# An output projection split into high and low parts, with its weights kept one layer at a time

## The chip, the cores and the metric

One core of one Trainium2 chip runs the whole program. The metric is the device time of that program in microseconds (us). The five queues of the core are named as the profile does: PE (TensorE matmuls) and PEld (its weight loads), DVE (VectorE), ACT (ScalarE), POOL (GpSimd) and SP (SyncE, which here only issues DMAs).

## The reference, cut to what matters

The input is cut into 128 sequences of 46 patches, 5888 tokens. A token embedding with a layer norm is followed by two retention layers and then by a mixture of eight experts, of which each token uses two. The change is in the retention layers, in the line that ends with `@ Wo[i]`:

```python
for i in range(L):                       # L = 2 layers, D = 256
    xn = layer_norm(x, ln1_scale[i], ln1_bias[i])
    heads = retention(xn, Wq[i], Wk[i], Wv[i], gammas)
    y = group_norm(heads, gn_scale[i], gn_bias[i], H)
    tmp = xn @ Wg[i]
    swish = tmp * jax.nn.sigmoid(tmp)
    x = swish * y @ Wo[i] + x
    xn2 = layer_norm(x, ln2_scale[i], ln2_bias[i])
    x = jax.nn.gelu(xn2 @ ffn_w1[i]) @ ffn_w2[i] + x
```

## The kernel before, in words

**Tiling and stages.** The tokens are worked in 16 blocks of 368 (8 sequences), which makes 32 items over two layers. `run` (L88) goes through the iterations n = -1 to 34. Each iteration works on several items at once, each in another stage: `STAGES` (L41) gives how many iterations late a stage is. `attend` takes item n, `mix` item n-1, `feed` item n-2. The stage `embed` makes the inputs of layer 1 and runs for n = -1 to 14; `load` brings the inputs of layer 2 from memory; `finish`, `route`, `place` and `scatter` lead layer 2 over to the experts, from n = 19 on. After the last iteration 99 tiles of 128 rows pass through the experts (L862, L882), paced by PE.

**Order.** Each engine has its own instruction stream, written out by hand in its `iteration` function, and each waits on semaphores. The order on PE is that of `group_order` (L138): q and k (L669), the embedding (L654), transposes of y (L740) and of xn2 (L677), v and g (L669), then the output projection `wo` (L760, recorded as L654, since `product` is a helper), the first two FFN pieces `ffn1` 0 and 1 (L669; the transposes of xf stand between them in layer 2), the router logits, scores (L787), two more FFN pieces, the product with v (L806), the last four FFN pieces, and the second FFN product (L707). `BANKS` (L176) gives each result its PSUM bank. `wo` has banks 1, 3 and 2, and `ffn1` 1 has bank 2 again, so it can't begin before DVE has added the third part of `wo` to the residual (L1220, `add("wo", ...)`).

**The output projection.** Its input is the gated value: ACT takes yT out of PSUM with the group norm's scale and bias (L1002), POOL multiplies it by the gate (L1708), and PE waits for both halves (L757). `product` then makes three row groups of two matmuls, 128x128 (or 128x112) by 128x256, in F32. Both layers' weights lie in `w_o` (L281), loaded by one DMA at the start (L961).

**High and low parts.** Most other products are already split: an operand is rounded to F32R (the high part, by ACT), the difference is taken by DVE or POOL (the low part), and `product_of_halves` (L657) makes three passes of F32R matmuls: high by high, low by high, high by low. L1207 (`hid_lo`) is such a subtraction on DVE, of 128x368 elements with both inputs in SBUF.

**Around the change.** ACT after L1002: high and whole xn2T (L977, L972), xf (L1011, layer 2), v (L972), tanh of g (L1028), then the gelu pieces. DVE: the sine products (L1331), in layer 1 the embedding's add and layer norm (L1220, L1167, L1171, L1369, L1373), the gates (L1381), a second measurement of the embedding (L1167, L1171), the add of `wo` (L1220). POOL: the gating (L1708), the low part of xn2T (L1682), the rotation sums (L1715), later the roots of the norms and the scatter (L1742).

Of the kernel before, what the change touches and what calls it, by code (L numbers as in the profile page):

```python
# [7 lines left out]
ALU = mybir.AluOpType  # L8
ACT = mybir.ActivationFunctionType
F32 = mybir.dt.float32  # L10
# [4 lines left out]
P = 128  # L15
# [37 lines left out]
RAW = 1024  # L53

# [138 lines left out]
def build(nc, x_d, w_tok_d, w_att_d, w_f1_d, w_f2_d, w_rt_d, w_gu_d, w_dn_d, fm_d, tm_d, rope_d, decay_d, sq_d, small_d, out_d):  # L193
# [4 lines left out]
    with ExitStack() as ctx:  # L198
# [3 lines left out]
        def sem(name):  # L202
            return ctx.enter_context(nc.semaphore(name))
# [51 lines left out]

        one = ctx.enter_context(ExitStack())
        def buf(name, shape, dt=F32):
            return sb(name, shape, dt, one)
# [22 lines left out]
        w_o = buf("w_o", [P, LAYERS, DC, D])  # L281
# [71 lines left out]
        early_normed = sem("early_normed")  # L353
        xfT_padded = sem("xfT_padded")
# [3 lines left out]
        w_o_in = sem("w_o_in")  # L358
# [4 lines left out]
        def event(name, stage, per=1, unit=1):  # L363
            return Event(sem(name), stage, per, unit)
# [11 lines left out]
        lo_ready = {"xnT": event("xnT_lo", "turn", DC), "xn2T": event("xn2T_lo", "feed", DC)}  # L376
        lo_ready["hid"] = event("hid_lo", "feed", FC)
        hi_ready = {"xnT": event("xnT_hi", "turn", DC), "xn2T": event("xn2T_hi", "feed", DC), "hid": event("hid_hi", "feed", FC)}
# [23 lines left out]
        dn_in = [sem(f"dn_in{e}") for e in range(EXPERTS)]  # L402
# [78 lines left out]
        def _(sp):  # L481
# [20 lines left out]
            def iteration(it):  # L502
# [80 lines left out]
                if it.n == -1:  # L583
                    pad()
                if it.n == ITEMS + 1:
                    w.at(lo_ready["xn2T"], DC)
                    apart()
                    load_expert(3)
# [5 lines left out]
            def load_expert(e):  # L594

                sp.dma_start(w_e_raw[:, e, GU:2 * GU], w_gu_d[:, e].rearrange("p c n -> p (c n)")).then_inc(raw_gu_in[e], 16)
                sp.dma_start(w_e_raw[:, e, 2 * GU:2 * GU + DN], w_dn_d[:, e].rearrange("p c n -> p (c n)")).then_inc(dn_in[e], 16)
# [30 lines left out]
        def _(pe):  # L628
# [3 lines left out]
            def iteration(it):  # L632
# [8 lines left out]
                if it.n == 1:  # L641
                    pe.wait_ge(w_o_in, 16)
# [9 lines left out]
                def product(out, pairs):  # L652
                    for n, (a, b) in enumerate(pairs):
                        last = pe.matmul(out, a, b, start=n == 0, stop=n == len(pairs) - 1)  # L654
                    return last
# [99 lines left out]
                if it.has("mix"):  # L755
                    l = it.layer("mix")
                    w.at(gated, DC)  # L757
                    for j, m in enumerate(ROWS):
                        bk, done = start(("wo", j))
                        product(bk[0:m, 0:D], [(yT[:, c, j * P:j * P + m], w_o[:, l, c]) for c in range(DC)]).then_inc(done, 1)  # L760
# [177 lines left out]
        def _(act):  # L938
# [22 lines left out]
            act.dma_start(w_o[:], w_att_d[:, :, 4]).then_inc(w_o_in, 16)  # L961

            def iteration(it):
# [40 lines left out]
                if it.has("feed"):  # L1004
                    leave_normed("feed", "xn2T", xn2T, 2, [("hi", 0), ("whole", 0), ("hi", 1), ("whole", 1)])
                if it.n == ITEMS + 1:
                    split_experts(0, 1)
# [34 lines left out]
                if it.n == 0:  # L1042
                    for q in range(4, 6):
                        early_hi_part(q)
                gelu(0)
# [29 lines left out]
                if it.has("turn"):  # L1075
                    leave_normed("turn", "xnT", xnT, 0, [("hi", 0), ("hi", 1), ("whole", 0), ("whole", 1)])
                if it.n == ITEMS + 1:
                    split_experts(3, 5)

# [48 lines left out]
        def _(dve):  # L1128
# [24 lines left out]
            def iteration(it):  # L1153
# [149 lines left out]
                if it.n == BLOCKS:  # L1303
                    dve.memset(xfT[:, :, BLOCK:3 * P], 0.0).then_inc(xfT_padded, 1)
                    dve.wait_ge(xfT_padded, 1)
# [69 lines left out]
                if it.n == 1:  # L1375
                    dve.wait_ge(weights_split, 4)
                if it.has("attend"):
                    for c in range(DC):
                        w.next(tanh_ready)
                        bk, free = full(w, ("g", c))  # L1380
                        dve.scalar_tensor_tensor(gate[it.parity("attend")][:, c], th[:, c], 1.0, bk[:, 0:BLOCK], ALU.add, ALU.mult).then_inc(free, 1)  # L1381
# [34 lines left out]
                if it.has("embed"):  # L1416
                    w.next(roots["embed1"])
                    lower("embed2", 3).then_inc(xn_lowered["embed"].sem, 1)
                    last = normalise(hb, x_in[it.parity("embed")], "embed2")
                    if it.n == -1:  # L1420
                        last.then_inc(early_normed, 1)
                        dve.wait_ge(early_normed, 1)
# [29 lines left out]
                if it.has("feed"):  # L1452
                    add("ffn2", mid2, mid2, 2)
                    left(w, ("ffn2", 2))
                if it.n == BLOCKS + 1:
                    split_weights(8)
                    split_weights(9)
# [184 lines left out]
        def _(pool):  # L1642
# [108 lines left out]
            for e in range(EXPERTS):  # L1751

                pool.wait_ge(dn_in[e], 16)
                pool.sem_inc(dn_ready, 1)
# [107 lines left out]
```

## Time and profile before

| | |
|---|---|
| median of 3 runs | 1878.31 us (1878.24 to 1885.6) |
| the profiled execution, its own time | 1878.29 us |
| its span, first to last instruction | 1876.5 us |
| mean granted TensorE clock | 0.967 of full speed |
| busy share of the span | PE 94%, PEld 87%, DVE 64%, POOL 51%, ACT 47% |

The span is 1.8 us shorter than the execution's own time, which is that of the median. Times in the timeline count from the span's start. A row of the timeline merges equal instructions that follow each other: start, length, engine, line, operation, tiles written and read, shape, count, and in brackets the idle time before it and what ended it.

### The profile page before, as it was taken

The page shows a single profiled execution, that of the slowest core. Times are in us where ns is not written, and L with a number is a line of the kernel's source. Part 1 is how long each engine was busy: PE and PEld are TensorE (multiplying, and loading weights), DVE is VectorE, ACT ScalarE, POOL GpSimd, SP SyncE. Part 2 cuts the span into 40 slices and gives each one's busy share as a digit, 9 for nine tenths or more (in the row PEclk, how much of TensorE's full clock was granted, in tenths as well). Part 3 has the DMA queues.
Part 4 walks back from the last instruction along what each step waited for, and adds up shares of the span by engine and source line. Part 5 has one row for each costly group of instructions (what it writes and reads, how often), then busy time and mean ns, then how long its engine had stood idle before and what let it go on. Part 6 is the DMA issues. An engine that isn't in the chain of part 4 may idle for free.

```text
span 1876.5 us, 49919 instructions
## 1 busy us (share of the span) xinstructions
PE 1770.3 (94%) x18254; PEld 1624.2 (87%) x18255; DVE 1192.8 (64%) x3314; ACT 887.4 (47%) x1850; POOL 948.1 (51%) x996
## 2 busy tenths in 40 slices
PE   5799999999999998999999999988699999999996
PEld 4699889999999998999999999988588888888885
DVE  5757666756766657677778777777664444444442
ACT  3355445545555554656665666656322222222221
POOL 4444443344543454578877777765463333333333
PEclk8799999999999999999999999998799999999998
DMA  6111111122120121112222212215543333333332
GB/s 213 50 66 66 58 50 50 50 70 70 59 73 34 47 76 64 42 63 71 79 72 67 75 59 83 73 53 188 189 92 51 51 51 51 51 51 51 52 52 32
DMA packets 85155, 131.18 MB, mean 70 GB/s; under 512 B 10608, under 2 KB 67056, under 8 KB 83952
## 3 DMA queue, kind: packets, MB, share of 16 engines
q1 hardware_dynamic: 64464, 98.44, 16.0%
q0 software_dynamic: 19248, 26.56, 8.3%
q10 hardware_dynamic: 1264, 3.67, 0.5%
q8 instruction: 128, 2.10, 0.5%
q14 instruction: 51, 0.42, 0.1%
HBM read 58.79 MB, written 45.71 MB: 56 GB/s over the span
## 4 chain that ended last, share of the span: by engine, by line
PE 78%; DVE 10%; ACT 4%; issue 3%; POOL 2%; DMA 2%; SPq 0%; POOLq 0%; DVEq 0%; ACTq 0%
PE ps L669 22%; PE ps L862 15%; PE ps L707 13%; PE ps L882 9%; PE ps L654 8%; PE ps L806 3%; PE ps L869 2%; DVE hb L1373 2%; PE ps L787 2%; PE ps L677 2%; DVE stat_embed L1167 2%; PE ps L848 1%; DVE hb L1369 1%; DVE x_mid L1220 1%; ACT xfT L972 1%
## 5 line engine op out<-in xcount | busy, mean ns | idle before, releaser
L862 PE MATMUL ps<-w_e,e_inT 128*128 x1188 | 316.4, 416 | 7.0 <-DVE w_e L1499 4.8
L669 PE MATMUL ps<-xn2T,w_f 128*128 128x368 f32 x1536 | 304.0, 347 | 9.1 <-POOL xn2T L1682 3.1
L707 PE MATMUL ps<-w_f,hid 128*128 128x256 f32 (+1 forms) x2304 | 287.6, 282 | 3.5 <-ACT hid L977 3.4
L707 PEld LDWEIGHTS ps<-w_f,hid 128*128 128x128 f32 (+1 forms) x2304 | 277.9, 184 | 6.2 <-ACT hid L977 6.2
L669 PEld LDWEIGHTS ps<-xn2T,w_f 128*128 128x128 f32 x1536 | 264.3, 193 | 20.4 <-DVE x_mid L1220 6.7
L862 PEld LDWEIGHTS ps<-w_e,e_inT 128*128 128x128 f32 x1188 | 226.6, 191 | 58.3 <-issue 7.6
L1207 DVE TENSOR_TENSOR hid<-hid_whole,hid 128x368 fp32r<-128x368 f32 x256 | 145.4, 570 | 135.1 <-ACT hid_whole L972 134.8
L669 PE MATMUL ps<-xnT,w_att 128*128 128x368 f32 x1152 | 222.8, 349 | 6.8 <-DVE w_f L1202 4.4
L1583 DVE SCALAR_TENSOR_TENSOR e_hid<-ps,e_gate,e_act 128x512 f32<-128x512 f32 x99 | 74.3, 751 | 223.1 <-PE ps L862 222.8
L669 PEld LDWEIGHTS ps<-xnT,w_att 128*128 128x128 f32 x1152 | 206.9, 197 | 9.5 <-DVE w_f L1202 4.6
L1766 POOL DMA_INDIRECT out<-e_out,index x99 | 155.6, 1572 | 105.4 <-POOL index L1762 57.4
L977 ACT ACTIVATE hid<-ps 128x368 fp32r<-128x368 f32 x256 | 122.9, 480 | 165.1 <-PE ps L669 161.9
L1682 POOL TENSOR_TENSOR xnT<-xnT_whole,xnT 128x368 fp32r<-128x368 f32 x64 | 56.9, 909 | 277.1 <-ACT xnT_whole L972 277.1
L882 PE MATMUL ps<-w_e,e_hidT 128*128 x792 | 187.6, 380 | 2.3 <-DVE running L1486 1.4
L1689 POOL TENSOR_TENSOR qkr<-qk,rope 128x368 f32<-128x368 f32 x128 | 125.0, 1002 | 69.8 <-ACT qk L972 69.6
L882 PEld LDWEIGHTS ps<-w_e,e_hidT 128*128 128x128 f32 x792 | 142.7, 190 | 18.4 <-issue 3.1
L1331 DVE TENSOR_TENSOR swapped_qk<-swapped_qk,rope 128x736 f32<-128x736 f32 x64 | 71.2, 1118 | 120.9 <-DMA swapped_qk<-qk 120.9
L1762 POOL COPY index<-token_of 128x1 int32 (+1 forms) x99 | 28.8, 291 | 218.9 <-DMA out<-e_out,index 166.0
L972 ACT ACTIVATE hid_whole<-ps 128x368 f32<-128x368 f32 x256 | 123.1, 481 | 0.3 <-DVE hid L1207 0.3
L1715 POOL TENSOR_TENSOR qkr<-qkr,swapped_qk 128x368 f32<-128x368 f32 x128 | 122.3, 985 | 1.4 <-DVE swapped_qk L1331 1.4
L972 ACT ACTIVATE qk<-ps 128x368 f32<-128x368 f32 x128 | 58.1, 477 | 131.4 <-PE ps L669 130.9
L1742 POOL DMA_INDIRECT expert_rows<-resid_xf,pos_i x96 | 100.6, 1047 | 29.8 <-issue 27.1
(199 smaller groups left out, 3177.2 us busy)
## 6 DMA issues: line engine op xcount, KB each, us to landing
swapped_qk<-qk SPq DMA_DIRECT2D x128, 184.0 KB, 2.2
e_in<-expert_rows SPq DMA_DIRECT2D x99, 132.5 KB, 2.1
patches<-in_x SPq DMA_DIRECT2D x16, 736.0 KB, 4.2
w_e<-in_w_gu SPq DMA_DIRECT2D x8, 1024.0 KB, 7.6
embedded<-hb SPq DMA_DIRECT2D x16, 256.0 KB, 2.2
between_layers<-x_mid SPq DMA_DIRECT2D x16, 256.0 KB, 2.2
x_in<-between_layers SPq DMA_DIRECT2D x16, 256.0 KB, 2.7
hb<-embedded SPq DMA_DIRECT2D x16, 256.0 KB
```

What stands on the lines that cost most here:

```text
L654: last = pe.matmul(out, a, b, start=n == 0, stop=n == len(pairs) - 1)
L669: last = pe.matmul(out, a, b, start=k == c == 0, stop=k == 2 and c == n - 1)
L707: return pe.matmul(out[0:m, 0:D], hid[:, z, f, j * P:j * P + m], w_f2[:, x, f], start=k == f == 0, stop=k == 2 and f == FC - 1)
L862: last = pe.matmul(ps[:, 1 + 2 * n + u, :], e_inT[u][:, x, c], w_e[:, bass.ds(e, 1), at:at + EFF].rearrange("p a n -> p (a n)"), start=k = ...
L882: last = pe.matmul(ps[:, 7, 0:D], e_hidT[u][:, f], w_e_raw[:, bass.ds(e, 1), at:at + D].rearrange("p a n -> p (a n)"), start=f == 0, stop= ...
L972: act.activation(out, bk[0:rows, 0:cols], func, **kw).then_inc(free, 1)
L977: act.activation(out, by_seq(bk[:, 0:BLOCK]) if key[0] == "xnT" else bk[:, 0:BLOCK], func, **kw).then_inc(hi_ready["hid" if key[0] == "ffn ...
L1207: dve.tensor_tensor(hid[:, 1, f], hid_whole[:, f % 3], hid[:, 0, f].bitcast(F32), ALU.subtract).then_inc(lo_ready["hid"].sem, 1)
L1689: signal("attend", pool.tensor_tensor(qkr[:, n].rearrange("p (q t) -> p q t", t=SEQ), qk[:, n].rearrange("p (q t) -> p q t", t=SEQ), cosin ...
L1715: pool.tensor_tensor(qkr[:, n], qkr[:, n], swapped_qk[:, n], ALU.add).then_inc(rotated.sem, 1)
L1742: pool.indirect_dma_start(rows_d, bass.IndirectOffsetOnAxis(pos_i[0:m, n:n + 1], 0), xf[it.parity("scatter")][0:m, j], None).then_inc(scat ...
L1766: pool.indirect_dma_start(out_d, bass.IndirectOffsetOnAxis(index[u][:], 0), e_out[u][:], None, compute_op=ALU.add).then_inc(e_added[u].sem ...
```

## The change

The output projection is made in three F32R passes by `product_of_halves` in place of one F32 product. For this ACT writes the high part of each half of the gated yT (`yT2[:, 0, c]`), waiting for POOL's gating of that half, and DVE writes the low part (`yT2[:, 1, c]`), waiting for ACT. PE waits for the high parts, and in the third pass of the first row group for the low parts; its wait for `gated` goes. `w_o` holds the high and low part of one layer at a time. The raw weights come by a DMA of half the size at the start, and those of layer 2 by a second DMA on SP at n = 2; they are split by ACT and DVE at n = 0 and n = 16, and PE waits for the split at the start of n = 1 and n = 17. The two new buffers lie outside the phases' shared memory; the scratch that the program sets aside for dynamic DMAs is halved to 8192 bytes. Eight semaphores of the experts' down weights become two, each for four experts.

```diff
+SCRATCH = 8192
...
+        w_o_raw = sb("w_o_raw", [P, DC, D])
+        yT2 = sb("yT2", [P, 2, DC, BLOCK], F32R)
...
-        w_o = buf("w_o", [P, LAYERS, DC, D])
+        w_o = buf("w_o", [P, 2, DC, D], F32R)
...
@@ sync, iteration
+                if it.n == 2:
+                    sp.wait_ge(w_o_split, 1)
+                    sp.dma_start(w_o_raw[:], w_att_d[:, 1, 4]).then_inc(w_o_in, 16)
...
@@ sync, load_expert
-                sp.dma_start(w_e_raw[:, e, 2 * GU:2 * GU + DN], w_dn_d[:, e].rearrange("p c n -> p (c n)")).then_inc(dn_in[e], 16)
+                sp.dma_start(w_e_raw[:, e, 2 * GU:2 * GU + DN], w_dn_d[:, e].rearrange("p c n -> p (c n)")).then_inc(dn_in[e // 4], 16)
...
@@ tensor, iteration
-                if it.n == 1:
-                    pe.wait_ge(w_o_in, 16)
+                for n, layers in ((1, 1), (BLOCKS + 1, 2)):
+                    if it.n == n:
+                        pe.wait_ge(w_o_split, layers)
...
                 if it.has("mix"):
-                    l = it.layer("mix")
-                    w.at(gated, DC)
                     for j, m in enumerate(ROWS):
                         bk, done = start(("wo", j))
-                        product(bk[0:m, 0:D], [(yT[:, c, j * P:j * P + m], w_o[:, l, c]) for c in range(DC)]).then_inc(done, 1)
+                        product_of_halves(bk[0:m, 0:D], [([w_o[:, k, c] for k in range(2)], [yT2[:, k, c, j * P:j * P + m] for k in range(2)])
+                                                         for c in range(DC)], None if j else "yT", swapped=True).then_inc(done, 1)
...
@@ scalar: start, then iteration (after leave_normed of "feed")
-            act.dma_start(w_o[:], w_att_d[:, :, 4]).then_inc(w_o_in, 16)
+            act.dma_start(w_o_raw[:], w_att_d[:, 0, 4]).then_inc(w_o_in, 16)
...
+                if it.has("mix"):
+                    for c in range(DC):
+                        w.at(gated, c + 1)
+                        act.activation(yT2[:, 0, c], yT[:, c], ACT.Copy).then_inc(hi_ready["yT"].sem, 1)
...
@@ scalar: before gelu(0), and at the end of the iteration
                     for q in range(4, 6):
                         early_hi_part(q)
+                    w_o_hi_part(1)
...
+                if it.n == BLOCKS:
+                    full(w, ("wo", 2))
+                    w_o_hi_part(2)
...
+            def w_o_hi_part(layers):
+
+                act.wait_ge(w_o_in, 16 * layers)
+                act.activation(w_o[:, 0], w_o_raw[:], ACT.Copy).then_inc(w_o_hi, 1)
...
@@ vector: ahead of the gates (L1381), and at the end of the iteration
+                if it.has("mix"):
+                    for c in range(DC):
+                        w.at(hi_ready["yT"], c + 1)
+                        dve.tensor_tensor(yT2[:, 1, c], yT[:, c], yT2[:, 0, c].bitcast(F32), ALU.subtract).then_inc(lo_ready["yT"].sem, 1)
                 if it.has("attend"):
                     for c in range(DC):
                         w.next(tanh_ready)
...
+                for n, layers in ((0, 1), (BLOCKS, 2)):
+                    if it.n == n:
+                        dve.wait_ge(w_o_hi, layers)
+                        dve.tensor_tensor(w_o[:, 1], w_o_raw[:], w_o[:, 0].bitcast(F32), ALU.subtract).then_inc(w_o_split, 1)
...
@@ gpsimd
-                pool.wait_ge(dn_in[e], 16)
+                pool.wait_ge(dn_in[e // 4], 16 * 4)
...
@@ kernel
-    nc = _bacc.Bacc("TRN2", target_bir_lowering=False, num_devices=1)
+    nc = _bacc.Bacc("TRN2", target_bir_lowering=False, num_devices=1, dynamic_dma_scratch_size=SCRATCH)
```

## Rows read from the trace of the kernel before

**Rows 1.** The page's busy time, share and count of each engine.
```profile
PE 1770.3 (94%) x18254; PEld 1624.2 (87%) x18255; DVE 1192.8 (64%) x3314; ACT 887.4 (47%) x1850; POOL 948.1 (51%) x996
```

**Rows 2.** The page's chain that ended last, by engine.
```profile
PE 78%; DVE 10%; ACT 4%; issue 3%; POOL 2%; DMA 2%; SPq 0%; POOLq 0%; DVEq 0%; ACTq 0%
```

**Rows 3.** The line L654: durations in ns, min/median/max, first and last start.
```profile
L654 PE MATMUL ps<-w_o,gates_yT x384: 377/379/796, 75.6 to 1270.0; 128*128 128x256 f32 x128, 128*112 128x256 f32 x64
```

**Rows 4.** Timeline of PE, iterations 7 and 8 (layer 1).
```profile
307.89 3.11 PE L669 MATMUL ps<-w_att,xnT 128*128 128x256 f32 x24
310.85 2.25 PE L669 MATMUL ps<-xnT,w_att 128*128 128x368 f32 x12
312.93 2.75 PE L654 MATMUL ps<-w_o,gates_yT 128*128 128x256 f32 x12
315.33 2.71 PE L669 MATMUL ps<-xn2T,w_f 128*128 128x368 f32 x12
...
356.38 1.28 PE L669 MATMUL ps<-xn2T,w_f 128*128 128x368 f32 x6 [0.38 <-DVE x_mid L1220]
```

**Rows 5.** Timeline of the other engines around `wo`, iteration 7.
```profile
309.88 2.10 POOL L1708 TENSOR_TENSOR gates_yT<-gates_yT 128x368 f32<-128x368 f32 x2
310.03 3.36 DVE L1373 SCALAR_TENSOR_TENSOR hb<-hb,rstd_embed,tm 128x256 f32<-128x256 f32 x3
310.30 0.69 ACT L972 ACTIVATE xn2T_whole<-ps,fm 128x368 f32<-128x368 f32 x1
...
311.94 2.27 POOL L1682 TENSOR_TENSOR xn2T<-xn2T_whole,xn2T 128x368 fp32r<-128x368 f32 x2
...
313.31 0.97 DVE L1381 SCALAR_TENSOR_TENSOR gates_yT<-th,ps 128x368 f32<-128x368 f32 x2
...
314.17 3.77 POOL L1715 TENSOR_TENSOR qkr<-qkr,swapped_qk 128x368 f32<-128x368 f32 x4
...
315.64 1.05 DVE L1220 TENSOR_TENSOR x_mid<-ps,x_in 128x256 f32<-128x256 f32 x3
```

**Rows 6.** The chain that ended last, in iteration 7: start, us, what.
```profile
315.73 0.98 DVE x_mid L1220 x3
```

**Rows 7.** Three lines of DVE: durations in ns, min/median/max.
```profile
L1207 DVE TENSOR_TENSOR hid<-hid_whole,hid x256: 505/542/1132, 114.2 to 1313.1; 128x368 fp32r<-128x368 f32 x128
...
L1373 DVE SCALAR_TENSOR_TENSOR hb<-hb,rstd_embed,tm x48: 479/1193/1204, 19.9 to 589.3; 128x256 f32<-128x256 f32 x32, 112x256 f32<-112x256 f32 x16
...
L1381 DVE SCALAR_TENSOR_TENSOR gates_yT<-th,ps x64: 522/528/540, 47.3 to 1234.9; 128x368 f32<-128x368 f32 x64
```

**Rows 8.** Timeline around `wo`, iteration 26 (layer 2).
```profile
1038.05 1.77 DVE L1331 TENSOR_TENSOR swapped_qk<-swapped_qk,rope 128x736 f32<-128x736 f32 x1
...
1039.18 2.77 PE L654 MATMUL ps<-w_o,gates_yT 128*128 128x256 f32 x12
...
1040.61 0.83 ACT L1028 ACTIVATE th<-ps 128x368 f32<-128x368 f32 x2
...
1041.53 3.77 POOL L1715 TENSOR_TENSOR qkr<-qkr,swapped_qk 128x368 f32<-128x368 f32 x4
...
1043.37 1.25 PE L669 MATMUL ps<-xn2T,w_f 128*128 128x368 f32 x6
...
1044.58 1.13 DVE L1207 TENSOR_TENSOR hid<-hid_whole,hid 128x368 fp32r<-128x368 f32 x1
```

**Rows 9.** Timeline where iteration 1 begins, and where iteration 16 ends.
```profile
58.32 5.81 PE L669 MATMUL ps<-xnT,w_att 128*128 128x368 f32 x24 [0.23 <-ACT xnT L977]
...
59.06 1.29 DVE L1254 TENSOR_TENSOR y<-ps,groot 128x512 f32<-128x512 f32 x2
...
687.08 0.42 DVE L1220 TENSOR_TENSOR x_mid<-ps,x_mid 112x256 f32<-112x256 f32 x1 [1.17 <-PE ps L707]
```

**Rows 10.** Timeline of PE at a gap; busy times behind it (clock: the third number from the end).
```profile
242.12 0.28 PE L806 MATMUL ps<-v,pt 46*46 46x32 f32 x1 [2.36 <-issue]
...
242.00:245.40 3.40, 3.28 (x11) 3.21 (x12) 0.00 (x0) 1.42 (x4) 0.00 (x0) 0.50 0.02 5
```

More of the change, by code:

```diff
@@ L352, in build @@
         early_hi = sem("early_hi")
-        early_normed = sem("early_normed")
-        xfT_padded = sem("xfT_padded")
+        settled = sem("settled")
         early_split = [sem(f"early_split{q}") for q in range(2)]
@@ L357, in build @@
         half_split = sem("half_split")
-        w_o_in = sem("w_o_in")
+        w_o_in, w_o_hi, w_o_split = sem("w_o_in"), sem("w_o_hi"), sem("w_o_split")
         cleared = sem("cleared")
@@ L376, in build @@
         lo_ready = {"xnT": event("xnT_lo", "turn", DC), "xn2T": event("xn2T_lo", "feed", DC)}
+        lo_ready["yT"] = event("yT_lo", "mix", DC)
         lo_ready["hid"] = event("hid_lo", "feed", FC)
-        hi_ready = {"xnT": event("xnT_hi", "turn", DC), "xn2T": event("xn2T_hi", "feed", DC), "hid": event("hid_hi", "feed", FC)}
+        hi_ready = {"xnT": event("xnT_hi", "turn", DC), "xn2T": event("xn2T_hi", "feed", DC), "hid": event("hid_hi", "feed", FC), "yT": event("yT_hi", "mix", DC)}
         rotated = event("rotated", "attend", 4)
@@ L401, in build @@
         last_counted, last_placed = sem("last_counted"), sem("last_placed")
-        dn_in = [sem(f"dn_in{e}") for e in range(EXPERTS)]
+        dn_in = [sem(f"dn_in{k}") for k in range(2)]
         dn_ready = sem("dn_ready")
@@ L1303, in iteration @@
                 if it.n == BLOCKS:
-                    dve.memset(xfT[:, :, BLOCK:3 * P], 0.0).then_inc(xfT_padded, 1)
-                    dve.wait_ge(xfT_padded, 1)
+                    dve.memset(xfT[:, :, BLOCK:3 * P], 0.0).then_inc(settled, 1)
+                    dve.wait_ge(settled, 2)
                 if it.has("finish"):
@@ L1420, in iteration @@
                     if it.n == -1:
-                        last.then_inc(early_normed, 1)
-                        dve.wait_ge(early_normed, 1)
+                        last.then_inc(settled, 1)
+                        dve.wait_ge(settled, 1)
                 hid_lo(7)
```

## The prediction

> **What bounds the kernel now.** I read the page's busy shares first, then its chain, then the timeline of two steady iterations. PE is busy 94% of the span and DVE 64% [rows 1], and PE holds 78% of the chain, DVE 10% [rows 2]. So a shorter matmul group pays only where no other engine sets PE's next start. That is not so behind the output projection (`wo`). In layer 1 PE goes from v to g to `wo` to the FFN pieces without a gap, and then stops for 0.38 us until DVE has added the third part of `wo` [rows 4]. DVE is the late one there: it works without a pause from the embedding's norm through the gates and a second measurement to that add, which ends at 316.69, and `ffn1` 1 starts at 316.75 [rows 5]. The chain that ended last runs through just this add [rows 6]. Of iterations 2 to 14, all but 5, 8 and 13 show the same distances to 0.02 us, and these three have DVE no earlier. The slot where the change puts two more DVE subtractions is thus on the path.
>
> **The part that gains.** The old product is 384 records, 12 per iteration, two for each F32 matmul [rows 3]. From its start at 312.93 to the next group's at 315.33 are 2.40 us, 0.200 us a record [rows 4]. F32R matmuls of the same 256 columns take 310.85 - 307.89 = 2.96 us for 24, or 0.123 each [rows 4]. The new product has 3 row groups x 3 passes x 2 halves = 18 of them: 2.22 us. The gain is 0.18 us per iteration, 32 x 0.18 = 6 us, 0.3% of the time; with all operands early that is all there is to win.
>
> **The part that costs, layer 1.** Two high parts on ACT: 128x368 copies, about 0.83 us for the two, as the two tanh of that size [rows 8]. xn2T leaves at 310.99 and the gating ends at 311.98 [rows 5], so the second is done by 312.5, before PE comes. Queued behind them on ACT are v and the tanh of g; they slip by about 0.9 us, and the gates then wait for the low parts anyway. I cost ACT at nothing here; DVE's lateness covers it.
>
> Two low parts on DVE: DVE comes free at 313.39, 0.46 us into `wo` [rows 5]. The nearest row for a subtraction of this size and both inputs in SBUF is L1207: 0.54 us in the median but 1.13 at most [rows 7]. The 1.13 us belong to those that run while POOL adds two SBUF tensors: one such runs at 1044.58 inside POOL's L1715 [rows 8], and all 14 that lie inside L1715 took 0.88 to 1.13. L1373 shows it too: 0.48 alone, 1.19 in the median, because POOL works beside it nearly always, while L1381, with one input in PSUM, is never over 0.54 [rows 7]. In our slot POOL goes from L1682 straight into L1715 until 317.94 [rows 5]. So I take 1.13 each, not 0.54: 2.2 us, and the low parts are ready at 315.6. PE has done 4 of 18 matmuls by 313.4, does one at the first low part and then waits. The 13 left take 1.6 us, so `wo` ends near 317.2 instead of 315.33. DVE goes on with the gates, the measurement (2.25 us as before) and the add: `ffn1` 1 moves from 316.75 to 319.0, by 2.2 us. PE's own way, 317.2 + 1.2 for `ffn1` 0, is shorter, so DVE sets it. Behind this PE has no gap in the iteration that could give the time back. Iterations 1 to 14: 14 x 2.2 = 31 us. With unslowed subtractions it would be 14 x 1.08 = 15.
>
> **Layer 2.** The embedding's norm is gone, but the sine product ends at 1039.82 (itself slowed by POOL's gating), 0.64 us into `wo` [rows 8]. POOL is again busy, until 1045.30. Two low parts at 1.13: 1042.1; 13 matmuls more: 1043.7, where `ffn1` 0 began at 1041.60, so everything behind moves by 2.0 us (`ffn1` 1 from 1043.37 [rows 8]). On ACT the copies and the wait for the gating now stand ahead of xf, v and the tanh, which ended at 1041.44 [rows 8]; they end near 1043, and the add of `wo` near 1044.6, just within the moved start. Ten iterations (21 to 28, 30, 31) and iteration 18 have this distance: 11 x 2.0 = 22. In 19, 20 and 29 the sine product is early and the late gating and ACT's queue set it: 3 x 1.3 = 4. Iteration 16, where DVE comes 2.0 us late from splitting weights, I put at 3. Iterations 15 and 17, with an idle DVE, gain 0.1 each. Iteration 32 runs without `attend`; 0.5.
>
> **Once only.** The wait for `w_o_split` stops PE at the start of iteration 1 until DVE has finished iteration 0 and one 128x512 subtraction. PE began at 58.32 and DVE ended at 60.35 [rows 9]; with some 0.7 to 1.1 us more that is 3 us. At the start of iteration 17 it is the last add, 687.50 [rows 9], plus 0.7 us: 1.4. What stands behind the wait is PE's whole queue. SP's new DMA at n = 2 stands ahead of nothing that is waited for then. The eight down-weight semaphores made two delay only a count that the experts need much later: nothing. The halved DMA scratch: nothing between 0 and the rival below.
>
> Sum without the clock: 31 + 3 + 22 + 4 + 0.5 - 0.2 + 4.4 = 65 us.
>
> **The clock.** PE will stand still for about 2.1 of 2.3 us in each `wo`. Behind a gap of 2.36 us that ended at 242.12 the granted clock was at half, 1.2 GHz, for the stretch to 245.40 [rows 10]; 11 PE records took 3.3 us there, where 12 matmuls of 368 columns take 2.25 at the full clock, 2.4 GHz [rows 4]. So a fall costs 1.2 to 1.3 us. Not every gap brings one: it is 0 to 31 falls, 0 to 40 us. I take ten, 13 us, since the gaps to come are near 2.36 us but broken by one matmul. Total 1878.3 + 65 + 13 = 1956. The profiled execution's own time, 1878.29, is the median, so nothing is to be carried over.
>
> **A rule against a row.** Rows: the slowed subtraction takes 1.13 us [rows 7, 8]. The Trainium skill, "SBUF — State Buffer", "Who interferes with whom", says that a DVE instruction with two SBUF inputs contends with a GpSimd one that reads SBUF, and that whoever issues first has the shared port for its whole instruction while "the other fully blocks". By that rule my choice of 1.13 over 0.54 is right in kind, but each low part would wait out a whole POOL instruction.
>
> **Rivals.** (a) The subtractions run at 0.54 us. For it: the median of L1207 [rows 7]. Against: POOL's unbroken work in the slot. Layer 1 gives 15, layer 2 about 14 x 1.3 = 18, the rest 5, no fall of the clock: 38 us, 1916. (b) DVE is held for the whole of a POOL instruction (3.77 / 4 = 0.94 us [rows 5]) before each low part: 0.94 + 0.54 = 1.48, or 0.7 us more for the two; 28 x 0.7 = 20 us, and with the clock falling in most iterations 20 more: 1990. This is the case of the page's rule above. Against it: L1207 under L1715 never took over 1.13. (c) Not slower: the low parts are done before PE has made the first four matmuls. The point from which it decides is DVE free 2.2 us earlier than now, at 311.2 in iteration 7, as in iterations 15 and 17. Then only the gain of 6 us is left, less 4 for the two starts: 1876. For it speaks only that DVE is busy 64%; against it, that it is busy without a break there [rows 5]. (d) The halved scratch makes POOL wait for each indirect DMA to land. A store of the experts' rows is then some 3.8 us instead of 1.3 from the next, six per iteration: about 12 us in each of 16 iterations, over 2050. Nothing in the trace shows such a want. (e) F32R here is no faster than F32: 18 x 0.2 = 3.6, a further 1.4 us in each iteration, 2000; L669 and L707 speak against it.
>
> **How the numbers follow.** Forecast (65 us and some falls) 0.60; (a) 0.22; (b) 0.10; (c) 0.04; (d) and (e) 0.02 each. The range takes in (a) and the unknown number of falls up to nearly (b): 1912 to 1985; what is left out is 0.12 or so. A measurement of this kernel tells apart about 0.5%. Faster by over that needs more than (c) gives: 0.01. Same: 0.04. Slower: 0.95.
>
> **What the changed profile would show.** Right: two DVE subtractions into yT2 of 1.0 to 1.2 us each just ahead of L1381 in both layers; PE stopped inside `wo` with "<-DVE yT2" twice per iteration; the idle before `ffn1` 1 grown in layer 1; iterations of layer 1 of 41.5 us instead of 39.3; the 18 matmuls at 0.12 us each where they run. Wrong: subtractions of 0.54 us (a); a `wo` of 2.2 us without stops (c); POOL idle between its L1742 (d). The sum fails most easily in the clock and in whether later gaps on PE absorb a part of the 2 us.

## The result: 1952.5 us against 1880.1

| | before | after |
|---|---|---|
| median of 4 runs | 1880.08 us (1878.24 to 1885.6) | 1952.49 us (1951.22 to 1956.47) |
| profiled execution: time, span | 1878.29, 1876.5 us | 1952.91, 1951.1 us |
| start of the span to iteration 1's `wo` | 75.6 us | 78.4 us |
| iterations 1 to 15, from `wo` to `wo` | 587.0 us | 613.2 us |
| iterations 16 to 31, likewise | 603.2 us | 648.0 us |
| the rest | 610.7 us | 611.5 us |

The 4 runs of the kernel before are the 3 on record above and one more. The changed kernel is slower: ratio 1.0384, 95% interval 1.0356 to 1.0412. Of 74.6 us of span, 71.0 are lost between the first `wo` and the last, 1.7 us per iteration in layer 1 and 2.8 in layer 2. The page's busy shares answer to [rows 1]:

```profile
PE 1791.3 (92%) x18446; PEld 1641.3 (84%) x18447; DVE 1249.5 (64%) x3380; ACT 914.3 (47%) x1916; POOL 972.5 (50%) x996
```

and its chain that ended last, by engine, to [rows 2]:

```profile
PE 66%; DVE 16%; ACT 5%; issue 5%; POOL 4%; DMA 4%; SPq 1%; POOLq 0%; DVEq 0%; ACTq 0%
```

No engine's share says why it is slower: DVE is at 64% before and after. The chain does, with DVE's part up from 10% to 16%. The waits of PE say where (who waits for whom, us, times, the longest):

```profile
PE ps L677 <- DVE yT L1400: 31.2, 45, 2.1
...
PE ps L813 <- issue: 11.6, 16, 2.0
...
PE ps L677 <- ACT yT L1016: 10.3, 17, 5.2
...
PE ps L677 <- DVE x_mid L1240: 7.2, 15, 0.8
```

L1400 is the new subtraction, L1016 the new copy, and L1240 the add of `wo`, L1220 before. The stops at "issue", which no other engine ends as far as the profile shows, were in no term of the prediction's sum. The wait for the copies was in part there before: PE waited 7.2 us for POOL's gating.

**Layer 1.** Timeline of the changed kernel, iteration 7, around `wo`, which answers to [rows 4, 5] (start, us, engine and line, what, in brackets the idle time before it and what ended it):

```profile
319.01 3.35 DVE L1393 SCALAR_TENSOR_TENSOR hb<-hb,rstd_embed,tm 128x256 f32<-128x256 f32 x3
...
320.92 3.19 POOL L1710 TENSOR_TENSOR xn2T<-xn2T_whole,xn2T 128x368 fp32r<-128x368 f32 x2
320.99 0.51 ACT L1016 ACTIVATE yT<-gates_yT 128x368 fp32r<-128x368 f32 x1 [0.61 <-POOL gates_yT L1736]
...
321.91 0.63 PE L677 MATMUL ps<-w_o,yT 128*128 128x256 f32 x4
322.29 0.98 DVE L1400 TENSOR_TENSOR yT<-gates_yT,yT 128x368 fp32r<-128x368 f32 x2
...
322.87 2.26 PE L677 MATMUL ps<-w_o,yT 128*128 128x256 f32 x14 [0.33 <-DVE yT L1400]
...
323.19 0.97 DVE L1405 SCALAR_TENSOR_TENSOR gates_yT<-th,ps 128x368 f32<-128x368 f32 x2
...
325.53 1.06 DVE L1240 TENSOR_TENSOR x_mid<-ps,x_in 128x256 f32<-128x256 f32 x3
...
326.64 1.27 PE L677 MATMUL ps<-xn2T,w_f 128*128 128x368 f32 x6 [0.50 <-DVE x_mid L1240]
```

The two subtractions take 0.98 us together (0.53 each, with an overlap on record), not 2.2. PE stops once in `wo`, for 0.33 us, and `ffn1` 1 begins 326.64 - 321.91 = 4.73 us behind `wo`, against 3.82 before (iteration 7: 316.75 - 312.93, the first of them in [rows 4]). So 0.9 us are lost there per iteration, not 2.2. POOL's splits of xn2T beside them took 3.19 us for two, where the same two took 2.27 [rows 5]. But iteration 7 as a whole, from `wo` to `wo`, is 2.5 us longer than before (41.8 us for 39.3), and 8, 9, 11 and 12 by 2.2 to 2.5. Further on in each of them PE stops for 1.0 to 1.3 us with no releaser on record, where before it did not; experiment 11 takes these stops up.

**Layer 2.** The same view of iteration 24:

```profile
1011.37 1.77 DVE L1351 TENSOR_TENSOR swapped_qk<-swapped_qk,rope 128x736 f32<-128x736 f32 x1
...
1012.50 0.28 PE L677 MATMUL ps<-w_o,yT 128*128 128x256 f32 x1
...
1012.96 0.62 PE L677 MATMUL ps<-w_o,yT 128*128 128x256 f32 x3 [0.18 <-ACT yT L1016]
1013.07 2.53 DVE L1400 TENSOR_TENSOR yT<-gates_yT,yT 128x368 fp32r<-128x368 f32 x2
...
1014.42 0.39 PE L677 MATMUL ps<-w_o,yT 128*128 128x256 f32 x1 [0.84 <-DVE yT L1400]
...
1015.24 0.83 ACT L1039 ACTIVATE th<-ps 128x368 f32<-128x368 f32 x2
1015.65 1.81 PE L677 MATMUL ps<-w_o,yT 128*128 128x256 f32 x13 [0.84 <-DVE yT L1400]
...
1018.87 1.26 PE L677 MATMUL ps<-xn2T,w_f 128*128 128x368 f32 x6
```

Here the picture is the forecast one: four matmuls, a stop, one, a stop, thirteen. A subtraction takes 1.30 us (the two overlap on record, so the pair is 2.53), and `ffn1` 1 begins 6.37 us behind `wo` instead of 4.19 [rows 8]. Iteration 24 is one of the two mildest, though. Of iterations 21 to 31 only 24 and 27 keep the full clock here. In the nine others a stretch of half clock (1.2 GHz) begins 2.7 to 4.9 us behind `wo`'s start, after its stops, and `ffn1` 1 comes at 7.6 to 8.3 us. The thirteen matmuls, 1.81 us above, take in iteration 23:

```profile
974.38 3.14 PE L677 MATMUL ps<-w_o,yT 128*128 128x256 f32 x13 [0.84 <-DVE yT L1400]
```

All 64 subtractions, by duration in ns:

```profile
L1400 DVE TENSOR_TENSOR yT<-gates_yT,yT x64: 526/1295/1380, 80.1 to 1341.9; 128x368 fp32r<-128x368 f32 x64
```

### The profile page after: what moved, and what is told of

Its sections match the earlier page's. It is cut to its first block, busy times and chain, and to the rows that moved or that the text cites. A ratio compares the mean times of both kernels' runs of the same rounds, so it can differ in the third digit from the quotient of the medians.

```text
span 1951.1 us, 50438 instructions
## 1 busy us (share of the span) xinstructions
PE 1791.3 (92%) x18446; PEld 1641.3 (84%) x18447; DVE 1249.5 (64%) x3380; ACT 914.3 (47%) x1916; POOL 972.5 (50%) x996
## 3 DMA queue, kind: packets, MB, share of 16 engines
q1 hardware_dynamic: 64608, 98.70, 15.6%
## 4 chain that ended last, share of the span: by engine, by line
PE 66%; DVE 16%; ACT 5%; issue 5%; POOL 4%; DMA 4%; SPq 1%; POOLq 0%; DVEq 0%; ACTq 0%
PE ps L677 18%; PE ps L869 14%; PE ps L715 12%; PE ps L889 9%; PE ps L662 5%; PE ps L813 3%; DVE yT L1400 2%; PE ps L876 2%; PE ps L794 2%; DVE hb L1393 2%; DVE stat_embed L1187 2%; DVE swapped_qk L1351 1%; POOL qkr L1717 1%; DMA swapped_qk<-qk 1%; PE ps L855 1%
## 5 line engine op out<-in xcount | busy, mean ns | idle before, releaser
L677 PE MATMUL ps<-xn2T,w_f 128*128 128x368 f32 x1536 | 299.1, 345 | 16.7 <-DVE x_mid L1240 6.9
L677 PE MATMUL ps<-xnT,w_att 128*128 128x368 f32 x1152 | 223.3, 349 | 10.7 <-DVE w_f L1222 4.4
L1227 DVE TENSOR_TENSOR hid<-hid_whole,hid 128x368 fp32r<-128x368 f32 x256 | 137.2, 537 | 140.0 <-ACT hid_whole L979 139.9
L1710 POOL TENSOR_TENSOR xnT<-xnT_whole,xnT 128x368 fp32r<-128x368 f32 x64 | 57.5, 920 | 283.9 <-ACT xnT_whole L979 283.9
L677 PE MATMUL ps<-w_o,yT 128*128 128x256 f32 (+1 forms) x576 | 108.9, 330 | 42.5 <-DVE yT L1400 31.2
L677 PEld LDWEIGHTS ps<-w_o,yT 128*128 128x128 f32 (+1 forms) x576 | 89.0, 216 | 59.8 <-DVE yT L1400 44.3
L1743 POOL TENSOR_TENSOR qkr<-qkr,swapped_qk 128x368 f32<-128x368 f32 x128 | 127.8, 1027 | 0.9 <-DVE swapped_qk L1351 0.9
```

The costliest lines, as they stand in the source:

```text
L677: last = pe.matmul(out, a, b, start=k == c == 0, stop=k == 2 and c == n - 1)
L1227: dve.tensor_tensor(hid[:, 1, f], hid_whole[:, f % 3], hid[:, 0, f].bitcast(F32), ALU.subtract).then_inc(lo_ready["hid"].sem, 1)
L1743: pool.tensor_tensor(qkr[:, n], qkr[:, n], swapped_qk[:, n], ALU.add).then_inc(rotated.sem, 1)
```

## The experiments

Each is timed against the kernel before on the same chip, whose runs gave 1879.9, 1879.4 and 1880.3 us in the three groups. "The change" in what follows is the changed kernel. The edits are shortened; `...` stands for what is left out. Experiments 2, 3 and 5 leave the low parts' share out of the product.

**1. The side edits alone**, on the kernel before.

```diff
+SCRATCH = 8192
-dn_in = [sem(f"dn_in{e}") for e in range(EXPERTS)]
+dn_in = [sem(f"dn_in{k}") for k in range(2)]
-    num_devices=1)
+    num_devices=1, dynamic_dma_scratch_size=SCRATCH)
```

> The kernel before with only the side parts of the change: the DMA scratch halved to 8192 bytes and the down weights' semaphores grouped by four. Main theory (the subtractions on DVE and PE's wait for them make the loss): no change, 1876 to 1884 us. Rival (the halved scratch makes POOL wait between indirect DMAs): over 1900 us, and the idle before the expert rows' stores (0.3 us each before) grows.

1877.97 us, ratio 0.9989 (0.9976 to 1.0001). The halved scratch and the joined semaphores cost nothing; rival (d) falls. The change also makes one semaphore (`settled`) of two that DVE signals to itself, which the diff above does not show; it is not in this run, but it is in 9.

**2. No low parts of yT.** All 18 matmuls stay.

```diff
-    for c in range(DC): dve.tensor_tensor(yT2[:, 1, c], ...)
+    w.at(hi_ready["yT"], DC)   # PE, ahead of wo
-    [yT2[:, k, c, j * P:j * P + m] for k in range(2)] ... None if j else "yT"
+    [yT2[:, 0, c, j * P:j * P + m] for k in range(2)] ... None
```

> The changed kernel without the two subtractions of yT's low part on DVE; the third pass of the output product reads the high part again (so the low part's share of the product is left out and the high part's counted twice), still 18 matmuls. Main theory: nearly all of the loss goes: 1877 us, which is 1880 less 6 for the faster matmuls plus 3 to 4 for the two starts. Second theory (PE's gaps with no releaser grew because PE has more instructions to fetch, 18 matmuls for 6): the gaps stay at some 22 us where they were 10, and with the clock's falls behind them it is 1890 to 1900.

1901.24 us, ratio 1.0123 (1.0107 to 1.0140). Neither theory holds: it is 24 us over the main one, and the stops without a releaser, which the second kept at 22 us, are down to 9.3. The low parts carry 51 of the 72 us; 21 stand without them. Timeline of PE, iteration 7:

```profile
310.80 2.28 PE L677 MATMUL ps<-w_o,yT 128*128 128x256 f32 x18
...
315.24 0.93 PE L677 MATMUL ps<-xn2T,w_f 128*128 128x368 f32 x4 [1.14 <-DVE x_mid L1241]
```

`wo` itself is faster, 2.12 us from its first matmul to the next group's, 0.118 each, against 2.40: rival (e) falls. But what it wins is idle ahead of `ffn1` 1, and more with it: DVE's gates wait for the tanh, which waits on ACT behind the copies (experiment 9).

**3. Twelve matmuls.** As 2, and the third pass is left out.

```diff
-    product_of_halves(...)
+    for n, (k, c) in enumerate(...):  # k in 2, c in 2
+        pe.matmul(bk[0:m, 0:D], yT2[:, 0, c, ...], w_o[:, k, c], ...)
```

> As the run without the low part, but with 12 matmuls: the third pass is left out altogether (the product misses yT's low part). Main theory: 6 x 0.12 x 32 = 23 us under the run with 18: 1854 us. Second theory: PE's gaps with no releaser fall as well, and the distance to the run with 18 is over 30 us.

1909.55 us, ratio 1.0156 (1.0137 to 1.0174): slower than 2, with a third of `wo` removed, where both theories had it at least 23 us faster. Timeline of PE, iteration 7:

```profile
320.56 1.58 PE L768 MATMUL ps<-w_o,yT 128*128 128x256 f32 x12
...
324.99 1.27 PE L677 MATMUL ps<-xn2T,w_f 128*128 128x368 f32 x6 [1.85 <-DVE x_mid L1242]
```

`ffn1` 1 starts 4.43 us behind `wo`, as in 2 (4.44), and the stop ahead of it has grown from 1.14 to 1.85 us. So PE's work is not on the path there at all. What differs besides is the clock: in iterations 1 to 31 it is at half for 126 us, against 36 in 2. The profile of 3 is of its slowest execution, but all four have a lower mean granted clock (0.949 to 0.959) than all four of 2 (0.969 to 0.971). That the wider stop brings this about is the likely reading; no run shows it by itself. The span and the mean granted clock of the two profiles, 2 first:

```profile
core 0: 1897.0 us, clock 0.971
```

```profile
core 0: 1914.5 us, clock 0.949
```

**4. The old product beside the new split.** F32 `wo`, both parts of yT made and not read, PE waiting for the low ones ahead of `wo`.

```diff
+    ACT: yT2[:, 0, c] = copy(yT[:, c]);  DVE: yT2[:, 1, c] = yT[:, c] - yT2[:, 0, c]
-    w.at(gated, DC)
+    w.at(lo_ready["yT"], DC)
```

> The kernel before, with its F32 output product and its weights, but with the high parts made by ACT and the low parts by DVE in the same places as in the change; PE waits for the low parts ahead of the product and uses neither. Main theory: DVE's place in the order makes the loss whatever PE multiplies. In layer 1 ffn1 1 moves by 0.9 to 1.3 us per iteration (14 iterations, 15 us), in layer 2 the whole product of 2.4 us stands behind the low parts, 3.1 us into it (15 iterations, 46 us): 1935 to 1950 us. Second theory: PE has no more instructions than before, so its gaps with no releaser stay at about 10 us.

1968.54 us, ratio 1.0473 (1.0455 to 1.0490), slower than expected. PE's wait for the low parts, 31.2 us in the change, has grown, since it has no first passes to run meanwhile:

```profile
PE ps L656 <- DVE yT L1386: 74.7, 32, 8.2
```

The change, which lets its high passes run first and has the shorter product, is 16 us better.

**5. The low parts made, but nobody waits for them.** As 2, with DVE's subtractions kept.

> The changed kernel with both subtractions still on DVE, but the third pass reads the high part again, so PE never waits for them (the low part is computed and left out of the product). Theory Q (DVE's queue ahead of the add of wo is the cost, PE's wait inside wo is not): in layer 1 ffn1 1 stays at 4.7 us behind wo's start, as in the change, and only the place of the idle time moves; in layer 2 it comes at 5.3 us in place of 6.4 and more; 1925 to 1938 us. Theory W (the wait inside the product is the cost): as the run without subtractions, 1901 us.

1915.22 us, ratio 1.0194 (1.0160 to 1.0227), 14 over 2 and 37 under the change. This cuts the cost of the low parts in two: what they take out of DVE's queue is 14 us, and PE's wait inside `wo`, with what it brings behind it, is 37. The time is under the range of theory Q and over that of W. In layer 1 `ffn1` 1 stands at 4.73 us as in the change, so the wait inside `wo` adds nothing to that place. Still, from `wo` 1 to `wo` 16 this run is 12.2 us shorter than the change (601.0 and 613.2): it has fewer stops without a releaser and less half clock. Timeline of DVE and PE in layer 2, iteration 24:

```profile
994.15 2.56 DVE L1401 TENSOR_TENSOR yT<-gates_yT,yT 128x368 fp32r<-128x368 f32 x2
...
998.86 1.27 PE L677 MATMUL ps<-xn2T,w_f 128*128 128x368 f32 x6 [0.79 <-DVE x_mid L1241]
```

The subtractions are as slow as in the change, and `ffn1` 1 still comes at 4.82 us, not 6.37. They lie under the time in which DVE would have waited for ACT's tanh anyway.

**6. The subtractions behind the gates.** One run.

```diff
     gates: th, bk -> gate[...]
+    low parts of yT (moved here from ahead of the gates)
```

> The changed kernel with the two subtractions behind the two gates on DVE. If how long a subtraction takes hangs on what POOL does at that moment, they take 1.1 to 1.3 us each in both layers; if in layer 1 they took 0.53 us because DVE came straight from its three slowed embedding instructions, they are slowed in layer 1 now, and ffn1 1 there moves from 4.7 to some 6.7 us behind wo's start. In layer 2 they end near 6.2 us and not 3.1: 3 us more per iteration. Together 2000 to 2030 us; 1990 if layer 1 stays unslowed.

2043.89 us. Later low parts hold PE longer, and the clock is at half for 182 us of iterations 1 to 31. In layer 1 the same two instructions, against POOL's other operations, took other times:

```profile
334.79 1.96 DVE L1405 TENSOR_TENSOR yT<-gates_yT,yT 128x368 fp32r<-128x368 f32 x2
```

0.98 us in the change, 1.96 here (0.73 and 1.30, overlapping). The expectation's second explanation, by the three slowed embedding instructions ahead of them, fits all rows: in the change the 28 subtractions of iterations 1 to 14, which stand right behind these, took 0.53 us; iteration 15, the first without an embedding, took 1.32 each, and here, with the gates between, they are slow too. Which POOL instruction runs does not decide it: iteration 1 of the change has 0.53 us beside L1743, and layer 2 has 1.30 beside L1710. Why the one ahead matters is not shown.

**7. `ffn1` 0 ahead of `wo`**, so that PE has work while the parts are made.

```diff
+    yield "feed", ("ffn1", 0)
     for j in range(3):
         yield "mix", ("wo", j)
-    yield "feed", ("ffn1", 0)
```

> The changed kernel with ffn1 0 ahead of wo on PE. Theory Q: layer 1 does not gain, since the add of wo still ends at 4.7 us and ffn1 1 waits for it; layer 2 gains 0.9 us in 14 iterations, 13 us: 1936 to 1942 us. Theory W: each iteration gains up to 1.1 us, 1918 us.

1945.92 us, ratio 1.0343 (1.0312 to 1.0374). Only 7 us come back, less than either theory gave. PE waits 45.3 us for POOL's low part of xn2T, 3.1 in the change; `ffn1` 0 needs it, and it is itself late.

**8. `wo` behind `ffn1` 1 and the logits**, its add behind the second low part of `hid`.

```diff
     yield "route", ("logits", 0)
+    for j in range(3):
+        yield "mix", ("wo", j)
```

> The changed kernel with wo behind ffn1 1 and the logits on PE, and its add behind the second subtraction of hid on DVE. Nothing then waits for the add early. Theory Q and W alike: the losses in both layers go, PE keeps the 0.2 us of the faster product, and the starts cost 4: 1876 to 1890 us. If DVE's later masks become the wait in front of the product with v, 0.4 us per iteration more: up to 1900 us.

1939.68 us, ratio 1.0304 (1.0263 to 1.0345), 50 us above what was expected. PE's wait for the low parts of yT is down from 31.2 us to 3.6. Timeline of PE, one iteration of layer 1:

```profile
321.56 1.45 PE L677 MATMUL ps<-xn2T,w_f 128*128 128x368 f32 x7 [1.23 <-POOL xn2T L1710]
...
325.88 1.36 PE L794 MATMUL ps<-qkr 32*46 32x46 f32 x122 [0.74 <-POOL qkr L1743]
```

The first line stands ahead of `wo`, the second behind it. PE waits 44.4 us for xn2T and 13.9 for qkr over the execution. In 7 and in 8 the pinch has gone from DVE to POOL: moving `wo` away from the late low parts puts PE's next wait on POOL's results. That these come late because of the same subtractions is likely, but not shown.

**9. ACT's copies**, on the kernel before with the change's side edits: the buffer `yT2`, the halved scratch, the down weights' two semaphores and `settled`.

```diff
+    w.at(gated, c + 1)
+    act.activation(yT2[:, 0, c], yT[:, c], ACT.Copy)
```

> The kernel before with its F32 output product, and only the two high-part copies on ACT added in the change's place (nothing reads them). The prediction costed ACT's queue at nothing; against it stands the run without low parts, where the gates on DVE began 0.6 us later. If ACT's queue is that cost: the gates move from 0.38 to 0.97 us behind wo's start in layer 1 and from 1.9 to 2.8 in layer 2, ffn1 1 by 0.6 us in both, 28 iterations, 17 us and some falls of the clock: 1895 to 1903 us. If the prediction's nothing holds: 1880 us.

1893.74 us, ratio 1.0064 (1.0041 to 1.0087). Timeline of ACT, PE and DVE, iteration 7:

```profile
314.04 0.51 ACT L1011 ACTIVATE yT<-gates_yT 128x368 fp32r<-128x368 f32 x1 [0.61 <-POOL gates_yT L1714]
...
314.95 2.75 PE L656 MATMUL ps<-w_o,gates_yT 128*128 128x256 f32 x12
...
315.92 0.98 DVE L1387 SCALAR_TENSOR_TENSOR gates_yT<-th,ps 128x368 f32<-128x368 f32 x2 [0.50 <-ACT th L1034]
...
319.38 1.27 PE L671 MATMUL ps<-xn2T,w_f 128*128 128x368 f32 x6 [0.67 <-DVE x_mid L1226]
```

Two copies that nobody reads cost 13 us, a little under the range. Of the side edits, the scratch and the down weights' semaphores cost nothing by experiment 1. The loss is not one of clock: in iterations 1 to 31 it is at half for 31.5 us, less than the 44.2 before. The gates, 0.38 us behind the start of `wo` before, are at 0.97, and `ffn1` 1 at 4.43 instead of 3.82; in layer 2 at 5.3 instead of 4.19.

**10. One subtraction of 736 columns for two of 368.**

```diff
-    for c in range(DC):
-        w.at(hi_ready["yT"], c + 1)
-        dve.tensor_tensor(yT2[:, 1, c], yT[:, c], ...).then_inc(lo_ready["yT"].sem, 1)
+    w.at(hi_ready["yT"], DC)
+    dve.tensor_tensor(yT2[:, 1], yT, ...).then_inc(lo_ready["yT"].sem, DC)
```

> The changed kernel with the two subtractions joined to one of 736 columns. If a slowed subtraction loses a fixed amount (0.76 us: 1.30 for 0.54), one instruction loses it once: 1.8 us in layer 2 in place of 2.6, as the sine product of that size takes 1.77, and layer 2 gains 0.7 us in 12 iterations: 1940 us. If the loss goes with the columns, it takes 2.5 us and the time is that of the change or, since the first low part comes later, 3 us more. Layer 1 stays as it is in both.

1928.39 us, ratio 1.0263 (1.0233 to 1.0294): 24 us better than the change, the largest gain of any edit to it that leaves nothing out. Timeline in layer 2, iteration 24:

```profile
998.84 1.69 DVE L1399 TENSOR_TENSOR yT<-gates_yT,yT 128x736 fp32r<-128x736 f32 x1
...
1000.58 1.92 PE L677 MATMUL ps<-w_o,yT 128*128 128x256 f32 x14 [1.23 <-DVE yT L1399]
```

The same work takes 1.69 us where two took 2.53. In layer 1 it took 0.91. What POOL costs is thus 1.69 - 0.91 = 0.78 us for the one of 736 columns, and 1.30 - 0.53 = 0.77 for each one of 368: it goes by the instruction, not by the column. That is the first case of the expectation, with more gained than it said (1928 and not 1940 us). The time at half clock in iterations 1 to 31 falls from 72 us to 38.

**11. The changed kernel once more.**

> The changed kernel once more, for a second profile. If the 22 us of PE's gaps with no releaser in iterations 1 to 31 belong to the change's instruction stream, they come back in the same iterations at the same size; if they vary between executions, another sum (the other kernels show 8 to 23 us).

1948.26 us. This was for the stops of PE that no other engine ends ("issue"). In iterations 1 to 31 they sum to 10.0 us before, 22.1 in the change and 20.6 in this second execution of it. Timeline of PE, iteration 5, first and second execution:

```profile
241.60 1.26 PE L794 MATMUL ps<-qkr 32*46 32x46 f32 x111
...
243.94 0.33 PE L794 MATMUL ps<-qkr 32*46 32x46 f32 x17 [1.07 <-issue]
```

```profile
239.34 1.26 PE L794 MATMUL ps<-qkr 32*46 32x46 f32 x111
...
241.96 0.33 PE L794 MATMUL ps<-qkr 32*46 32x46 f32 x17 [1.35 <-issue]
```

Both stop behind the same matmul, the 111th of the scores. The sum comes back and so do many of the places: iterations 7 to 11 have a stop of 0.9 to 2.0 us in both executions. Others do not: of 27 and 23 stops, one of 1.26 us in iteration 6 is in the second execution alone, and iteration 29 has 1.16 us and 0.28. So the stops belong in part to PE's stream of instructions, but not all are fixed. They do not follow the number of matmuls in their sum: experiment 2, with the same 18 in `wo`, has 9.3 us of them, 3 has 10.2, 4 has 12.1, 5 has 15.6, 6 has 10.3, 7 has 22.9, 8 has 17.5, 9 has 10.7, and 10 has 19.6. One pattern is clear, though. In iterations 7 to 12 no kernel with 6 or 12 matmuls in `wo` stops without a releaser (before, 1, 3, 4, 9 and 12), and every kernel with 18 does, for 3.1 to 8.9 us (the change twice, 2, 5, 6, 7, 8 and 10). That suggests that they have to do with the longer stream of PE. What makes them is open.

**12. The add of `wo` ahead of the second measurement**, on the kernel before: the try at something faster.

```diff
+    add("wo", mid, x_in[...]); measure("mix", ...)
     measure("embed", hb, "embed2", ...)
-    add("wo", mid, x_in[...]); measure("mix", ...)
```

> The kernel before, with the add of wo and its measurement moved ahead of the second measurement of the embedding on DVE; nothing else. If that add is what ffn1 1 waits for in layer 1, the 0.38 us stall goes and ffn1 1 comes at 3.6 us behind wo's start in place of 3.8: 14 x 0.2 to 0.25 = 3 us, 1876 to 1877 us. If the stall goes but the embedding's later root costs it elsewhere: 1880 us or more.

1878.13 us, ratio 0.9991 (0.9979 to 1.0004): the same. `ffn1` 1 comes 3.60 us behind `wo` in place of 3.82, and in place of that loss stands, in iteration 7 of this kernel:

```profile
316.08 1.41 PE L787 MATMUL ps<-qkr 32*46 32x46 f32 x128 [0.28 <-POOL qkr L1715]
```

The scores begin 5.06 us behind `wo` as before (5.07): the next late engine, POOL, set the same time. No kernel tried beats the one before.

## Why the forecast held, and where its steps did not

The forecast was 1956 us. The mechanism was the one that came: low parts on a DVE without slack, PE stopped inside `wo`, the clock falling behind the stops. But the sum of 65 + 13 meets 72 partly by luck: errors of both signs cancel.

| step | forecast, us | measured, us |
|---|---|---|
| the two starts | 4.4 | 2.9 + 1.2 |
| layer 1, queue of DVE | 31 | 14 x 0.9 = 13 |
| layer 2: 21 to 28, 30, 31, and 18 | 22 | 10 x 2.2 = 22, and 1.0 |
| layer 2: 19, 20, 29 | 4 | 0.5 + 1.1 + 2.2 = 3.8 |
| iteration 16, besides the start of 17 | 3 | 40.85 - 34.97 - 1.2 = 4.6 |
| clock | 13 | (71.9 - 44.2) of half clock: 11 |
| stops without a releaser | 0 | 22.1 - 10.0 = 12 |

The right-hand column sums to 72 of 74.6 us of span; the forecast's 0.5 for iteration 32 and 0.2 of gain are not in the table. The 0.9 and 2.2 us are shifts of `ffn1` 1 without a fall of the clock, and the lines of 18 to 20 are differences of whole iterations. Iteration 18 loses only 1.0 us, since PE's old wait of 1.67 us for POOL went; 29 has the same stops in `wo` as 24, and not those of 19 and 20. It is an account and not a measurement of each: a stop and a fall of the clock lie in the same microseconds, as in iteration 16, which holds 6.8 of the 27.7 us of half clock. For the clock, 1.3 us lost per 3.4 us stretch at half rate [rows 10] makes 27.7 x 1.3 / 3.4 = 11.

- **What bounds.** The stop of 0.38 us that the prediction gives to layer 1 [rows 4] is that of iteration 8, one of its three exceptions. In the common iteration it was 0.22: `ffn1` 1 comes at 3.82 us, and at 3.60 where DVE is early (experiment 12). The reading that DVE is the late one stands.
- **The gain** (0.18 us per iteration): F32R ran at 0.118, so the product is 0.28 us shorter. It does not show in the time: without its low parts the changed kernel still stops 1.14 us in experiment 2, and with six matmuls fewer the stop only grows in 3. The prediction let it act only where DVE is idle, in iterations 15 and 17; in the change even these begin `ffn1` 1 later, at 3.91 and 3.88 us for 3.60.
- **1.13 us for a subtraction, layer 1.** This step failed: 0.53 us. The rows had shown what POOL's L1715 does to a DVE instruction, and in this slot DVE meets POOL's L1682 behind L1373, where L1682 is the one that gives way (3.19 us instead of 2.27). PE stops once in `wo`, not twice, and iterations 2 and 4, with no other stops, are 40.4 and 40.5 us long. Iterations 7, 8, 9, 11 and 12 are 41.7 to 42.0 us, near the 41.5 that the prediction expected, but by luck: the stops without a releaser fill the place of the cost that did not come. Rival (a)'s price for a subtraction was right here, in half the kernel.
- **1.13 us, layer 2.** Mis-sized: 1.30, over the 1.13 and 1.20 that were the dearest in the rows of before [rows 7]. What the price is made of stands below.
- **"I cost ACT at nothing here; DVE's lateness covers it."** This step failed. Experiment 9 prices the copies at 13 us by themselves. The tanh slips behind the copies and v, the gates wait for the tanh, and the cover was only 0.4 us deep. In the change this is not added in full: the gates stand behind the subtractions too, and the two delays overlap (in layer 2 wholly: `ffn1` 1 at 4.82 us in 2 and in 5).
- **The starts, and iteration 16.** The starts came as forecast. Timeline of PE, the first matmuls of iterations 1 and 17:

```profile
60.66 1.60 PE L677 MATMUL ps<-xnT,w_att 128*128 128x368 f32 x4 [2.91 <-DVE w_o L1482]
...
721.57 1.68 PE L677 MATMUL ps<-xnT,w_att 128*128 128x368 f32 x8 [1.24 <-DVE w_o L1482]
```

- **The clock.** Right in size, and its ten falls were a choice: 27.7 us more of half clock are eight stretches of 3.4 us. The place was right too in layer 2, behind the two stops of `wo`. It is the term that swings most: half clock for 31.5 us (experiment 9) to 182 (6).
- **The stops without a releaser.** Absent from the sum, 12 us. They filled most of what layer 1's over-estimate (31 for 13) had left.

**Who waits for whom.** The pairs of POOL and DVE instructions, taken singly, show what a subtraction costs. First iteration 24, then iteration 7, then the kernel before at the 1.13 us of [rows 8]:

```profile
1012.33 1.64 POOL L1710 TENSOR_TENSOR xn2T<-xn2T_whole,xn2T 128x368 fp32r<-128x368 f32 x1
1013.07 1.30 DVE L1400 TENSOR_TENSOR yT<-gates_yT,yT 128x368 fp32r<-128x368 f32 x1
1013.93 1.26 POOL L1710 TENSOR_TENSOR xn2T<-xn2T_whole,xn2T 128x368 fp32r<-128x368 f32 x1
1014.29 1.30 DVE L1400 TENSOR_TENSOR yT<-gates_yT,yT 128x368 fp32r<-128x368 f32 x1
```

```profile
322.04 2.07 POOL L1710 TENSOR_TENSOR xn2T<-xn2T_whole,xn2T 128x368 fp32r<-128x368 f32 x1
322.29 0.53 DVE L1400 TENSOR_TENSOR yT<-gates_yT,yT 128x368 fp32r<-128x368 f32 x1
```

```profile
1044.34 0.97 POOL L1715 TENSOR_TENSOR qkr<-qkr,swapped_qk 128x368 f32<-128x368 f32 x1
```

In iteration 24 POOL's first split ends at 1013.97 and DVE's first subtraction 0.40 us later, POOL's second 0.83 behind that, and DVE's second 0.40 later again: they take turns. Of the 35 subtractions of over 1 us, 34 end 0.40 us behind the POOL instruction in whose time they began (the last, in iteration 32, does not), and the 736-column ones of layer 2 in experiment 10 end 0.78 us behind it, all but that of iteration 32. In layer 1 DVE goes first both times, and POOL's split ends 0.83 to 0.84 us behind the second subtraction, in all 14 iterations. So the price is what is left of the other engine's instruction, paid once per instruction, and that instruction may have been held up itself. The rows of before had it already: the L1207 at 1044.58 [rows 8] ends at 1045.71, 0.40 us behind POOL's end at 1045.31. Its 1.13 us are thus no fixed price.

The Trainium skill, "SBUF — State Buffer", "Who interferes with whom", calls this contention an exclusive lock; the words that the prediction quotes stand there on DVE's two-port modes. The trace agrees on the lock, with the 0.40 and the 0.83 us. It does not agree that whoever issues first goes first, as far as starts on record tell: in iteration 7 POOL's split starts at 322.04, 0.25 us ahead of the subtraction, and it is POOL that waits. Rival (b) had this mechanism. Its 1990 us are out, since it charged DVE in both layers, 1.48 us for each subtraction where layer 2 has 1.30, and a fall of the clock in most iterations; but what the prediction held against it, that L1207 never took over 1.13, was no evidence against a full wait.

How the 72 us build up, by the medians of the runs, each step on top of the one before: the copies 13 (9), the new product, the starts and the weights' split 8 more (2), the subtractions in DVE's queue 14 (5), and PE's wait for them inside `wo`, with what clock and stops without a releaser come with it, 37. In another order the parts would come out otherwise.

## What to carry to other kernels

A shorter matmul group is worth only what the engine that sets PE's next start lets through; find that engine first, and then ask what the new operands cost in its queue and in the queue of the one that feeds it (here ACT, 13 us, thought free). Before an elementwise operation is put on DVE beside a busy POOL, look for the row of the same pair of operations at the same moment, because the price can be 0.53 or 1.30 us and it can also fall on POOL. Look at when the slowed instruction ends, not only at how long it takes: here it was tied to the end of the other engine's instruction. One wide instruction in place of two paid that wait once, and gave back 24 of 72 us. Removing work from PE where it waits need not gain: in experiment 3 it lost 8 us, with a lower clock.

## What was not expected of the hardware

- The same 128x368 subtraction took 0.53 us in layer 1 and 1.30 in layer 2. In the first case POOL's second split beside it took 2.07 us instead of 1.16, in the second both engines wait in turn, each until the other's instruction is done. What decides who goes first is open: it is not the start on record, and DVE went first only right behind the embedding's instructions (experiment 6).
- A DVE subtraction with two inputs in SBUF lost 0.77 us beside POOL at 368 columns and 0.78 at 736.
- Twelve matmuls in place of 18 made the kernel 8 us slower (1909.6 and 1901.2), with the granted clock at half for 90 us more in the profiled executions.
- PE stops for about 1 us without a releaser, 10 us over iterations 1 to 31 before and 21 to 22 in two executions of the change, and in iterations 7 to 12 only in the kernels with 18 matmuls in `wo`. The cause was not found.
